# Cross-attention on 8 cores: row-half transposes next to the scores, contiguous loads on two queues, and a new order of stages

## The chip, the cores and the metric

The kernel runs on all 8 cores of one Trainium2 chip. Each core computes 128 rows of the output (4 cores for each of the 2 batches). No core talks to another. The metric is the device time of the slowest core, in microseconds (us).

## The reference, cut to what matters

```python
# hidden (2, 512, 256), context (2, 1024, 256), 16 heads of 64, all fp32
var = mean(hidden ** 2, axis=-1)
normed = hidden * rsqrt(var + 1e-6) * norm_w
q = split_heads(normed @ wq)            # wq, wk, wv: 256 x 1024
k = split_heads(context @ wk)
v = split_heads(context @ wv)
scores = einsum('bhqd,bhkd->bhqk', q, k)          # no scale
attn = softmax(scores)
ctx = einsum('bhqk,bhkd->bhqd', attn, v)
out = hidden + ctx.reshape(b, 512, 1024) @ wo     # wo: 1024 x 256
```

## The kernel before, in words

One core has 128 queries (Q), 1024 keys (KV), 16 heads of 64 columns. The heads are taken in 8 pairs t = 0 to 7; a pair fills 128 partitions.

**Split products.** Context, wk, wv, wo, queries, keys and the attention result are each held as a high part (a cast, made by ScalarE) and a low part (the difference, made by VectorE or GpSimd, the engine POOL). A product of two of them is three matmuls for each 128 rows of contraction: high-high, high-low, low-high (`SPLIT`). The contraction over D = 256 has two chunks, so a key or values product is six matmuls for one output tile. The query product uses plain fp32 with x not split, and so do the transposes and the product of probabilities and values.

**Loads.** All loads are issued by SyncE's queue (SP), in the order wk 0, context quarters 0 and 1, wv 0 and 1, x, the norm weights, context quarters 2 and 3, wq 0 and so on. The context comes in four quarters of 256 keys, wv in four column groups of 256, wk in the groups `WK_GROUPS`.

**The stages.** One list, `plan`, written out by hand, sets the order on TensorE, ScalarE and VectorE alike. Each engine walks through the whole list and executes in order what is its part of each entry. An entry is one of these:
- `("wk", i)`, `("c", i)`, `("wv", g)`, `("wo", i)`, `("x",)`: split a load. ScalarE casts (for x: squares and sums), VectorE or POOL subtracts. For x, POOL makes the reciprocal root (two steps) and VectorE scales x.
- `X`: transpose x. VectorE multiplies it by the norm weights. `Q`: queries of four pairs. `K`, t, half: keys of pair t, 512 of them. `V`: values of some columns for one or two tiles of 128 keys; ScalarE copies them out of PSUM.
- `S`, t: scores of both heads of a pair into their own PSUM banks. Each head uses 64 rows of the array, and the two heads' matmuls alternate. VectorE then takes the maxima. `E`, h: exponential by ScalarE. `N`, h: VectorE normalises the probabilities.
- `T`, h, half: transpose four of the head's eight key tiles (128 x 128 each) into one bank; ScalarE copies the bank to `probs_T`.
- `PV`, t: probabilities times values, eight key tiles for each of two heads in turns. It waits for the copy of the first four tiles at tile 0 and for that of the other four at tile 4. ScalarE and VectorE split the result.
- `O`, `OM`, `OL`: the output product of tiles 0 to 5, of 6, and of 7; then the residual is added and the result stored.

**Banks.** PSUM has four banks for the scores and four (`AUX`) for all other units, which take them in turn. TensorE begins a unit when the unit that had the bank before is freed. The bank of `O` is held to the end.

**The order before.** At the start, all four context quarters and wv 0 and 1 are split ahead of the copy of any values unit in the list. The first values units cover two column groups at once (512 columns, one key tile). In a round t, the list has PV(t-1), keys of pair t+1, splits of weights, the transposes of head 2t, one values unit, the transposes of head 2t+1, then the scores and softmax of pair t+1.

Lines: L283 casts the context, L290, L293 and L297 the weights wk, wv and wo. L286 squares x, L230 and L233 are POOL's two steps, L359 scales x, L368 multiplies by the norm weights. L326 is every difference made by VectorE. L278 copies values and transposed probabilities. L261 casts keys. L398 is the split product of keys and values, L432 the query product, L484 the transposes of probabilities, L473 the scores, L495 PV, L407 the output product, L414 the warm-up.

Of the kernel before, what the change touches and what calls it, by code (L numbers as in the profile page):

```python
# [7 lines left out]
def cross_attention_program(nc, x, nw_in, ctx_in, wq, wk, wv, wo, out):  # L8
# [5 lines left out]
    fp32 = mybir.dt.float32  # L14
# [5 lines left out]
    P = 128  # L20
    Q, D = x.shape
    DC = D // P
    BANK = 512
    KQ, KW = ctx_in.shape[1], ctx_in.shape[3]
# [3 lines left out]
    NT = wk.shape[1]  # L28
# [3 lines left out]
    VQ, VW = wv.shape[1], wv.shape[3]  # L32
    EPS = 1e-6
    WARM_UP = 8
    NA = 4
    WK_GROUPS = [(0, 1), (1, 2), (2, 5), (5, NT)]
    WV_FIRST = 2
# [3 lines left out]
    with ctx:  # L41
# [3 lines left out]
        def sem(name):  # L45
# [3 lines left out]
        xres = sb("xres", [P, D], fp32)  # L49
        nw = sb("nw", [P, DC], fp32)  # L50
# [35 lines left out]
        ld_nw = sem("ld_nw")  # L86
# [21 lines left out]
        aux_free = [sem(f"aux_free{i}") for i in range(NA)]  # L108
# [26 lines left out]
        SPLITS = {1: [("wk", 3)], 2: [("wv", 3)], 4: [("wo", 0)], 5: [("wo", 1)]}  # L135
        Q1_SLOT = 2
        V_PER_SLOT = [0, 1, 1, 1, 1, 2, 2]
        for t in range(NT):
            T = [[("T", 2 * t + j, i) for i in range(KH)] for j in range(2)]
            K = [("K", t + 1, i) for i in range(KH)]  # L140
            scores = ("S", t + 1)
            softmax = [("E", 2 * t + 2), ("E", 2 * t + 3), ("N", 2 * t + 2), ("N", 2 * t + 3)]
            if t == 0:
                plan += [*T[0], v_first[7], *T[1], scores, *softmax]
            elif t < NT - 1:
                V = [v_rest.pop(0) for _ in range(V_PER_SLOT[t])]
                plan += [("PV", t - 1), *([("Q", 1)] if t == Q1_SLOT else []), *V[:-1], *K, *SPLITS.get(t, []),
                         *T[0], V[-1], *T[1], scores, *softmax]
            else:
                plan += [("PV", t - 1), ("O",), *T[0], *T[1], ("OM",), ("PV", t), ("OL",)]  # L150
# [6 lines left out]
        held = number("O")  # L157
        others = [(held + 1 + m) % NA for m in range(NA - 1)]
        BANKS = [n % NA if n <= held else others[(n - held - 1) % (NA - 1)] for n in range(len(UNITS))]

        def bank(n):
            return AUX[BANKS[n]]

# [16 lines left out]

        block = ctx.enter_context(nc.Block())

        @block.sync
        def _(sp):
            def load_c(i):
                sp.dma_start(c_raw[:, i], ctx_in[:, i]).then_inc(ld_c[i], 16)  # L186

            def load_wk(i):
                a, b = WK_GROUPS[i]
                sp.dma_start(wk_raw[:, a:b], wk[:, a:b]).then_inc(ld_wk[i], 16)  # L190

            def load_wv(i):
                sp.dma_start(wv_raw[:, i], wv[:, i]).then_inc(ld_wv[i], 16)

            def load_wq(i):
                tiles = slice(BANK // Q * i, BANK // Q * (i + 1))
                sp.dma_start(wq_raw[:, tiles], wq[:, tiles]).then_inc(ld_wq[i], 16)
# [12 lines left out]
            load_wk(1)  # L210
            load_wk(2)
            load_wv(2)
            load_wq(1)
            load_wk(3)
            load_wv(3)
            sp.dma_start(wo_raw[:], wo).then_inc(ld_wo, 16)
            sp.wait_ge(o_done, 1)
            sp.dma_start(out, osb[:]).then_inc(st_out, 16)
            sp.wait_ge(st_out, 16)

        @block.gpsimd
        def _(pool):
# [16 lines left out]
            for what, *i in [u for u in plan if u[0] in ("wk", "wv", "wo")]:  # L239
# [5 lines left out]
                elif what == "wv" and i >= WV_FIRST:  # L245
# [8 lines left out]
        def _(act):  # L254
            def keys_hi(t, h):
# [24 lines left out]
            for what, *i in plan:  # L280
# [3 lines left out]
                elif what == "x":  # L284
                    act.wait_ge(ld_x, 16)
                    nc.scalar.activation(square[:], xres[:], ACT.Square, accum_out=ssq[:]).then_inc(sq_done, 1)  # L286
# [17 lines left out]
                elif what == "V":  # L304
                    g, groups, k, tiles = i
                    n = number("V", *i)
                    evacuate(n, v[:, k:k + tiles, VW * g:VW * (g + groups)],
                             bank(n).rearrange("p (k m) -> p k m", k=tiles))
                elif what == "T":
# [5 lines left out]
                    tiles = slice(KT // KH * half, KT // KH * (half + 1))  # L315
                    evacuate(n, probs_T[:, t % 2, j, tiles], bank(n).rearrange("p (k q) -> p k q", q=Q))
# [7 lines left out]
        def _(dve):  # L324
# [23 lines left out]
            for what, *i in plan:  # L348
# [7 lines left out]
                elif what == "x":  # L356

                    dve.wait_ge(rstd_done, 1)
                    nc.vector.tensor_scalar(xn[:], xres[:], rstd[:, 0:1], None, ALU.mult).then_inc(xn_done, 1)  # L359
                elif what == "wv" and i[0] < WV_FIRST:  # L360
                    dve.wait_ge(wv_hi, i[0] + 1)
                    lo(wv_hl[:, 1, i[0]], wv_raw[:, i[0]], wv_hl[:, 0, i[0]]).then_inc(wv_lo[i[0]], 1)
                elif what == "X":
                    n = number("X")
                    dve.wait_ge(*ready(n))
                    dve.wait_ge(ld_nw, 16)
# [19 lines left out]
                elif what == "OL":  # L386
                    n = number("O")
                    dve.wait_ge(aux_ready, len(UNITS) + 1)
                    nc.vector.tensor_tensor(osb[:], bank(n)[:, 0:D], xres[:], ALU.add).then_inc(o_done, 1)  # L389

        @block.tensor
        def _(pe):
# [8 lines left out]
            def output(tiles, n):  # L401
                for t in tiles:
                    pe.wait_ge(*freed(number("PV", t)))
                    if (t, t + 1) in [(a, a + 1) for a, _ in WO_GROUPS]:
# [5 lines left out]


# [4 lines left out]
            for what, *i in plan:  # L416
# [9 lines left out]
                elif what == "Q":  # L426
# [7 lines left out]
                    last.then_inc(aux_ready, 1)  # L434
                elif what == "K":
                    t, h = i
                    if h == 0:
                        pe.wait_ge(wk_lo[group_of(WK_GROUPS, t)], 1)
                    dst = bank(n).rearrange("p (g k) -> p g k", k=KW)
                    per = KQ // KH  # L440
                    for m in range(per if t == 0 else 1):
                        if t == 0:
                            pe.wait_ge(c_lo, per * h + m + 1)
                            part = slice(m, m + 1)
                        else:
                            part = slice(0, per)
                        last = split_product(dst[:, part], lambda l, c: wk_hl[:, l, t, c],
# [94 lines left out]
```

## Time and profile before

| | |
|---|---|
| median of 3 runs | 114.18 us (112.5 to 115.72) |
| the profiled execution | 113.26 us |
| its span, slowest core (core 5) | 111.5 us |
| spans of the 8 cores | 109.3 to 111.5 us |
| mean granted clock of the 8 cores | 0.959 to 1.000 |
| data moved by a core | 5.62 MB |

Busy time is the time in which an engine executes at least one instruction. PE is TensorE's matmuls; PEld its weight loads, which overlap them. The chain of waits is followed back from the last instruction: at each step to what released it, or to the instruction ahead of it on its engine. The granted clock of TensorE is given as a share: 1.00 is 2.4 GHz and 0.50 is 1.2 GHz. Times inside the span count from its start.

### The profile page before, as it was taken

The numbers are of one execution on the slowest core, as the hardware profiler recorded it, in microseconds if no ns is written. First come the engines' busy times: TensorE is split into PE (matmuls) and PEld (weight loads), VectorE is DVE, ScalarE is ACT, GpSimd is POOL, SyncE is SP. The second block draws the span as 40 slices with busy tenths as digits, with TensorE's granted clock in tenths as the row PEclk, the third lists the DMA queues.
The fourth block names the chain that finished last, engine by engine and source line by source line (L and its number), as shares of the span: only waits on it lengthen the run. The fifth ranks groups of instructions, "written<-read, shape, count | busy, mean of one in ns | idle before, by whom it ended". The sixth has DMA issues, their size and how long they took to land.

```text
span 111.5 us, 1971 instructions; the slowest of 8 cores (109.3 to 111.5 us)
## 1 busy us (share of the span) xinstructions
PE 102.0 (91%) x806; PEld 87.3 (78%) x806; DVE 52.9 (47%) x85; ACT 65.1 (58%) x123; POOL 13.3 (12%) x16
## 2 busy tenths in 40 slices
PE   4835499999999999999999999999999999999970
PEld 4724478968887789798978887897989798979960
DVE  0122770229540784388229807843862386238311
ACT  4133834365966379384847763793849384728610
POOL 2000300251130005100400000044004300000000
PEclk9996559999999999999999999999999999999999
DMA  2889999900000000000000000000000000000001
GB/s 62 112 129 295 329 272 345 376 15 0 0 0 0 0 0 6 0 3 0 3 6 0 0 0 6 0 0 0 0 6 0 0 0 0 0 6 0 0 0 47
DMA packets 2600, 5.62 MB, mean 50 GB/s; under 512 B 416, under 2 KB 928, under 8 KB 2464
## 3 DMA queue, kind: packets, MB, share of 16 engines
q1 hardware_dynamic: 2592, 5.51, 17.2%
q8 instruction: 6, 0.10, 0.4%
q14 instruction: 2, 0.02, 0.1%
HBM read 5.37 MB, written 0.13 MB: 49 GB/s over the span
## 4 chain that ended last, share of the span: by engine, by line
PE 86%; DMA 8%; DVE 1%; SPq 1%; issue 1%; ACT 1%
PE ps L398 41%; PE ps L495 14%; PE ps L484 13%; PE ps L473 11%; DMA wv_raw<-wv 8%; PE ps L432 3%; PE ps L407 3%; SPq L186 1%; DVE wv_hl L326 1%; ACT wv_hl L293 1%; PE ps L424 0%; DVE osb L389 0%; SPq L190 0%; DVE ctx_hl L326 0%; ACT ctx_hl L321 0%
## 5 line engine op out<-in xcount | busy, mean ns | idle before, releaser
L377 DVE TENSOR_REDUCE minus_max<-ps 128x1 f32<-128x1024 f32 x16 | 18.8, 1219 | 27.3 <-PE ps L473 27.3
L398 PE MATMUL ps<-wv_hl,c_hl 128*128 128x256 f32 (+1 forms) x144 | 27.5, 340 | 1.6 <-DVE wv_hl L326 1.6
L273 ACT ACTIVATE probs<-ps,minus_max 128x1024 f32<-128x1024 f32 x16 | 17.9, 1118 | 17.2 <-DVE minus_max L377 17.2
L398 PE MATMUL ps<-c_hl,wk_hl 128*128 128x512 f32 (+1 forms) x108 | 25.0, 381 | 3.1 <-DVE c_hl L326 3.1
L398 PEld LDWEIGHTS ps<-wv_hl,c_hl 128*128 128x128 f32 x144 | 21.7, 198 | 4.4 <-DVE wv_hl L326 1.8
L398 PEld LDWEIGHTS ps<-c_hl,wk_hl 128*128 128x128 f32 x108 | 18.9, 196 | 7.1 <-issue 2.8
L278 ACT COPY probs_T<-ps 128x512 f32<-128x512 f32 x32 | 17.2, 600 | 1.0 <-PE ps L484 1.0
L484 PE MATMUL ps<-ident,probs 128*128 128x128 f32 x128 | 16.5, 273 | 0.0
L495 PEld LDWEIGHTS ps<-probs_T,v 128*64 128x64 f32 x256 | 13.8, 137 | 2.7 <-issue 2.5
L495 PE MATMUL ps<-probs_T,v 128*64 128x128 f32 x256 | 15.8, 276 | 0.0
L484 PEld LDWEIGHTS ps<-ident,probs 128*128 128x128 f32 x128 | 14.6, 140 | 1.1
L326 DVE TENSOR_TENSOR k_hl<-ps,k_hl 128x512 fp32r<-128x512 f32 x16 | 11.0, 689 | 6.0 <-ACT k_hl L261 5.8
L261 ACT CAST k_hl<-ps 128x512 fp32r<-128x512 f32 x16 | 9.4, 591 | 7.2 <-PE ps L398 7.1
L473 PE MATMUL ps<-k_hl,q_hl 64*128 64x512 f32 x96 | 13.3, 408 | 0.0
L278 ACT COPY v<-ps 128x512 f32<-128x512 f32 x16 | 9.4, 592 | 6.7 <-PE ps L398 6.6
L345 DVE TENSOR_SCALAR probs<-probs,rec 128x1024 f32<-128x1024 f32 x16 | 12.1, 754 | 0.6
L473 PEld LDWEIGHTS ps<-k_hl,q_hl 64*128 64x128 f32 x96 | 8.4, 184 | 3.0 <-issue 1.5
L236 POOL TENSOR_TENSOR wo_hl<-wo_raw,wo_hl 128x1024 fp32r<-128x1024 f32 x2 | 4.8, 2386 | 27.1 <-ACT wo_hl L297 27.1
L236 POOL TENSOR_TENSOR wk_hl<-wk_raw,wk_hl 128x768 fp32r<-128x768 f32 (+1 forms) x3 | 4.4, 1465 | 21.2 <-ACT wk_hl L290 21.2
L414 PE MATMUL ps<-ident 128*128 128x128 f32 x16 | 3.8, 431 | 1.5 <-POOL ident L226 1.5
L283 ACT CAST c_hl<-c_raw 128x512 fp32r<-128x512 f32 x4 | 2.5, 618 | 4.3 <-DMA c_raw<-ctx 4.3
L414 PEld LDWEIGHTS ps<-ident 128*128 128x128 f32 x16 | 3.5, 330 | 1.5 <-POOL ident L226 1.5
(34 smaller groups left out, 47.3 us busy)
## 6 DMA issues: line engine op xcount, KB each, us to landing
c_raw<-ctx SPq DMA_DIRECT2D x4, 256.0 KB, 6.1
wv_raw<-wv SPq DMA_DIRECT2D x4, 256.0 KB, 8.5
wq_raw<-wq SPq DMA_DIRECT2D x2, 512.0 KB, 8.0
wo_raw<-wo SPq DMA_DIRECT2D x1, 1024.0 KB, 10.8
wk_raw<-wk SPq DMA_DIRECT2D x2, 384.0 KB, 8.7
wk_raw<-wk SPq DMA_DIRECT2D x2, 128.0 KB, 5.1
xres<-x SPq DMA_DIRECT2D x1, 128.0 KB, 8.4
out<-osb SPq DMA_DIRECT2D x1, 128.0 KB, 1.7
```

The costliest lines, as they stand in the source:

```text
L236: nc.gpsimd.tensor_tensor(dst, raw, hi.bitcast(fp32), ALU.subtract).then_inc(done, 1)
L261: nc.scalar.copy(k_hl[:, 0, t % 2, cols], bank(n)).then_inc(k_hi, 1)
L273: nc.scalar.activation(probs[:, h % 2], S[h % 2].rearrange("p b k -> p (b k)"), ACT.Exp, bias=minus_max[:, h:h + 1], accum_out=den[:, h:h ...
L278: nc.scalar.copy(dst, src).then_inc(aux_free[BANKS[n]], 1)
L326: return nc.vector.tensor_tensor(dst, raw, hi.bitcast(fp32), ALU.subtract)
L345: nc.vector.tensor_scalar(probs[:, h % 2], probs[:, h % 2], rec[:, h:h + 1], None, ALU.mult).then_inc(pn_ready, 1)
L377: nc.vector.tensor_reduce(minus_max[:, h:h + 1], S[h % 2].rearrange("p b k -> p (b k)"), AX.X, ALU.max, negate=True).then_inc(max_done, 1)
L398: last = mm(dst, lhs(l, c), rhs(r, c), start=(m == 0), stop=(m == len(terms) - 1))
L414: mm(AUX[NA - 1][:, 0:P], ident[:], ident[:], start=True, stop=True)
L473: last = mm(S[j][:, half], q_hl[rows(j), l, t], k_hl[rows(j), r, t % 2, BANK * half:BANK * half + BANK], start=(m == 0), stop=(m == len(SP ...
L484: last = nc.tensor.transpose(bank(n)[:, Q * m:Q * m + Q], probs[:, h % 2, P * k:P * k + P], ident[:])
L495: last = mm(bank(n)[rows(j), 0:Q], v[:, k, P * t + DK * j:P * t + DK * j + DK], probs_T[:, t % 2, j, k], start=(k == 0), stop=(k == KT - 1))
```

## The change

The transposes: head by head, each of the eight key tiles is transposed as two matmuls, one for the upper and one for the lower 64 queries, on 64 rows of the array each. The two go to two banks. All four units of a pair stand in a row in the list, directly ahead of the scores. PV waits for both copies of a head at key tile 0. The start: keys of pair 0 are made in two parts (`KP` is the first quarter of a half), and the splits of the context stand between products and their copies. Values units always cover one column group and two key tiles. The transposes of the last head and the last PV use other banks. The loads: every load reads one contiguous block of memory; wk 0, wv 0 and x with the norm weights in the same tensor are issued from ScalarE's queue after a table load written out ahead of them, the rest from SP. The warm-up has 9 products instead of 8. The splits of wv 1 are made by POOL instead of VectorE.

```diff
-        v_first = [("V", 0, WV_FIRST, k, 1) for k in range(KT)]
-        v_rest = [("V", g, 1, k, 2) for g in range(WV_FIRST, VQ) for k in range(0, KT, 2)]
-        plan = [("wk", 0), ("c", 0), ("c", 1), *(("wv", g) for g in range(WV_FIRST)), ("x",), ("c", 2), ("c", 3),
-                ("K", 0, 0), v_first[0], ("X",), v_first[1], v_first[2], ("wk", 1), ("Q", 0), ("K", 0, 1), ("wk", 2),
-                v_first[3], ("S", 0), ("E", 0), ("E", 1), ("N", 0), ("N", 1), v_first[4], v_first[5],
-                ("wv", 2), ("K", 1, 0), ("K", 1, 1), v_first[6]]
...
+        def V(g, *tiles):
+            return [("V", g, k) for k in tiles]
+
+        def T(t):
+            return [("T", 2 * t + j, i) for j in range(2) for i in range(KH)]
+
+        def softmax(t):
+            return [("S", t), ("E", 2 * t), ("E", 2 * t + 1), ("N", 2 * t), ("N", 2 * t + 1)]
...
+        plan = [("wk", 0), ("c", 0), ("KP", 0), ("wv", 0), *V(0, 0), ("c", 1), ("K", 0, 0), *V(0, 2), ("x",), ("c", 2),
+                ("KP", 1), *V(0, 4), ("c", 3), ("K", 0, 1), ("X",), ("Q", 0), ("wk", 1), *V(0, 6), ("wv", 1),
+                *softmax(0), *K(1), *V(1, 0, 2), ("wk", 2), *T(0), *softmax(1),
+                ("PV", 0), *K(2), *V(1, 4), ("wv", 2), *T(1), *softmax(2),
+                ("PV", 1), *K(3), ("Q", 1), *V(1, 6), ("wk", 3), *T(2), *softmax(3),
+                ("PV", 2), *K(4), *V(2, 0, 2), ("wv", 3), *T(3), *softmax(4),
+                ("PV", 3), *K(5), *V(2, 4, 6), ("wo", 0), *T(4), *softmax(5),
+                ("PV", 4), *K(6), *V(3, 0, 2), ("wo", 1), *T(5), *softmax(6),
+                ("PV", 5), *K(7), *V(3, 4, 6), *T(6), *softmax(7),
+                ("PV", 6), ("O",), *T(7), ("OM",), ("PV", 7), ("OL",)]
...
-        held = number("O")
-        others = [(held + 1 + m) % NA for m in range(NA - 1)]
-        BANKS = [n % NA if n <= held else others[(n - held - 1) % (NA - 1)] for n in range(len(UNITS))]
+        last = number("T", NH - 1, 0)
+        BANKS = [n % NA for n in range(last)] + [NA, NA + 1, last % NA]
...
-            load_wk(0)
-            load_c(0)
-            load_c(1)
-            for i in range(WV_FIRST):
-                load_wv(i)
-            sp.dma_start(xres[:], x).then_inc(ld_x, 16)
-            with nc.allow_non_contiguous_dma(reason="256 scales, two on each partition"):
-                sp.dma_start(nw[:], nw_in).then_inc(ld_nw, 16)
-            load_c(2)
-            load_c(3)
+            for i in range(KQ):
+                load_c(i)
...
+            nc.scalar.preload_act_table(ACT.Exp)
+            load_wk(act, 0)
+            load_wv(act, 0)
+            act.dma_start(x_and_nw[:], x_nw).then_inc(ld_x, 16)
...
-                    tiles = slice(KT // KH * half, KT // KH * (half + 1))
-                    evacuate(n, probs_T[:, t % 2, j, tiles], bank(n).rearrange("p (k q) -> p k q", q=Q))
+                    evacuate(n, probs_T[:, t % 2, j, :, rows(half)], bank(n).rearrange("p (k q) -> p k q", q=DK))
...
                     if half == 0:
-                        pe.wait_ge(pn_ready, h + 1)
-                    for m in range(KT // KH):
-                        k = KT // KH * half + m
-                        last = nc.tensor.transpose(bank(n)[:, Q * m:Q * m + Q], probs[:, h % 2, P * k:P * k + P], ident[:])
-                    last.then_inc(aux_ready, 1)
+
+                        continue
+                    pe.wait_ge(pn_ready, h + 1)
+                    for k in range(KT):
+                        for q in range(2):
+                            last = nc.tensor.transpose(bank(n - 1 + q)[:, DK * k:DK * k + DK],
+                                                       probs[rows(q), h % 2, P * k:P * k + P], ident[rows(q), rows(q)])
+                            if k == KT - 1:
+                                last.then_inc(aux_ready, 1)
...
-                            if k % (KT // KH) == 0:
-                                pe.wait_ge(*freed(number("T", 2 * t + j, k * KH // KT)))
+                            if k == 0:
+                                for half in range(KH):
+                                    pe.wait_ge(*freed(number("T", 2 * t + j, half)))
```

## Rows read from the trace of the kernel before

**Rows 1.** The page: busy time, and the chain's shares.
```profile
PE 102.0 (91%) x806; PEld 87.3 (78%) x806; DVE 52.9 (47%) x85; ACT 65.1 (58%) x123; POOL 13.3 (12%) x16
...
PE 86%; DMA 8%; DVE 1%; SPq 1%; issue 1%; ACT 1%
```

**Rows 2.** The chain in order of time: start us, us, what.
```profile
12.55 2.90 PE ps L398 x6
...
18.88 1.78 PE ps L432 x16
...
23.48 1.58 PE ps L473 x12
...
59.76 2.95 PE ps L398 x12
...
63.58 1.45 PE ps L398 x12
65.03 0.87 PE ps L484 x8
65.91 1.59 PE ps L473 x9
67.50 1.90 PE ps L495 x32
...
103.44 1.82 PE ps L484 x16
...
105.62 1.94 PE ps L495 x32
```

**Rows 3.** Groups by shape: busy us, mean ns | idle before.
```profile
L484 PEld LDWEIGHTS ps<-ident,probs 128*128 128x128 f32 x128 | 14.6, 140 | 1.1
...
L473 PEld LDWEIGHTS ps<-k_hl,q_hl 64*128 64x128 f32 x96 | 8.4, 184 | 3.0 <-issue 1.5
...
L326 DVE TENSOR_TENSOR c_hl<-c_raw,c_hl 128x512 fp32r<-128x512 f32 x4 | 2.7, 688 | 3.9 <-ACT c_hl L283 3.9
...
L283 ACT CAST c_hl<-c_raw 128x512 fp32r<-128x512 f32 x4 | 2.5, 618 | 4.3 <-DMA c_raw<-ctx 4.3
...
L297 ACT CAST wo_hl<-wo_raw 128x1024 fp32r<-128x1024 f32 x2 | 2.1, 1050 | 0.0
...
L290 ACT CAST wk_hl<-wk_raw 128x768 fp32r<-128x768 f32 x2 | 1.7, 837 | 0.0
```

**Rows 4.** The timeline, a round and the end: start us, us, engine, line.
```profile
72.86 1.05 ACT L297 CAST wo_hl<-wo_raw 128x1024 fp32r<-128x1024 f32 x1
...
73.81 1.08 ACT L278 COPY probs_T<-ps 128x512 f32<-128x512 f32 x2
...
74.76 0.61 ACT L278 COPY v<-ps 128x512 f32<-128x512 f32 x1
75.24 1.11 ACT L278 COPY probs_T<-ps 128x512 f32<-128x512 f32 x2
...
103.97 2.05 ACT L278 COPY probs_T<-ps 128x512 f32<-128x512 f32 x4 [0.96 <-PE ps L484]
```

**Rows 5.** The timeline of the start, its loads and x.
```profile
3.50 2.79 SPq L206 DMA_DIRECT2D nw<-norm_w  x1
...
11.61 0.41 ACT L286 ACTIVATE square<-xres 128x256 f32<-128x256 f32 x1
...
13.44 1.29 DVE L326 TENSOR_TENSOR c_hl<-c_raw,c_hl 128x512 fp32r<-128x512 f32 x2
...
15.91 0.61 DVE L368 TENSOR_SCALAR xnT<-ps,nw 128x128 f32<-128x128 f32 x2 [0.59 <-PE ps L424]
```

**Rows 6.** Windows: stretch, busy of PE, PEld, DVE, ACT, POOL; clock, DMA, GB/s.
```profile
0.00:6.00 6.00, 3.78 (x16) 3.49 (x16) 0.43 (x1) 1.87 (x3) 0.72 (x7) 1.00 0.56 88
6.00:8.00 2.00, 0.70 (x6) 0.73 (x6) 0.69 (x1) 0.47 (x2) 0.00 (x0) 1.00 0.87 133
9.40:16.40 7.00, 5.44 (x16) 4.38 (x17) 3.93 (x8) 3.92 (x8) 0.86 (x2) 0.51 0.98 305
```

More of the change, by code:

```diff
@@ L20, in cross_attention_program @@
     P = 128
-    Q, D = x.shape
+    Q, D = out.shape
     DC = D // P
     BANK = 512
-    KQ, KW = ctx_in.shape[1], ctx_in.shape[3]
+    KQ, KW = ctx_in.shape[0], ctx_in.shape[2] // DC
     KV = KQ * KW
@@ L107, in cross_attention_program @@
         aux_ready = sem("aux_ready")
[L108 removed]
+        aux_free = [sem(f"aux_free{i}") for i in range(NA + KH)]
         q_hi = sem("q_hi")
@@ L304, in _ @@
                 elif what == "V":
[L305 to L308, printed above, removed]
+                    g, k = i
+                    evacuate(number("V", g, k), v[:, k:k + 2, VW * g:VW * (g + 1)],
+                             bank(number("V", g, k)).rearrange("p (k m) -> p k m", k=2))
                 elif what == "T":
@@ L409, in output, with keys @@
                 return last
+            def keys(t, h, first, quarters):
+                part = slice(first, first + quarters)
+                return split_product(bank(number("K", t, h)).rearrange("p (g k) -> p g k", k=KW)[:, part],
+                                     lambda l, c: wk_hl[:, l, t, c],
+                                     lambda r, c: c_hl[:, r, KQ // KH * h + part.start:KQ // KH * h + part.stop, c], DC)
             pe.wait_ge(const, 2)
@@ L434, in _ @@
                     last.then_inc(aux_ready, 1)
+                elif what == "KP":
+                    h = i[0]
+                    if before(number("K", 0, h)) is not None:
+                        pe.wait_ge(*freed(before(number("K", 0, h))))
+                    pe.wait_ge(wk_lo[0], 1)
+                    pe.wait_ge(c_lo, KQ // KH * h + 1)
+                    keys(0, h, 0, 1)
                 elif what == "K":
                     t, h = i
-                    if h == 0:
+                    if t == 0:
+                        pe.wait_ge(c_lo, KQ // KH * (h + 1))
+                        keys(0, h, 1, 1).then_inc(aux_ready, 1)
+                    else:
                         pe.wait_ge(wk_lo[group_of(WK_GROUPS, t)], 1)
[L439 to L447, printed above, removed]
-                                             lambda r, c: c_hl[:, r, per * h + part.start:per * h + part.stop, c], DC)
-                    last.then_inc(aux_ready, 1)
+                        keys(t, h, 0, KQ // KH).then_inc(aux_ready, 1)
                 elif what == "V":
-                    g, groups, first, tiles = i
+                    g, first = i
                     if first == 0:
-                        for group in range(g, g + groups):
-                            pe.wait_ge(wv_lo[group], 1)
-                    for m in range(tiles):
+                        pe.wait_ge(wv_lo[g], 1)
+                    for m in range(2):
                         group, k = divmod(first + m, KW // P)
@@ L520, in by_columns, with by_groups @@
     def by_columns(w, width):
-        return np.ascontiguousarray(w.reshape(D // P, P, w.shape[1] // width, width).transpose(1, 2, 0, 3))
+        return np.ascontiguousarray(w.reshape(D // P, P, w.shape[1] // width, width).transpose(2, 1, 0, 3)).reshape(
+            w.shape[1] // width, P, D // P * width)
+    def by_groups(w, groups):
+        tiles = by_columns(w, P)
+        return np.concatenate([tiles[a:b].transpose(1, 0, 2).ravel() for a, b in groups])
+    BANK = 512
     shared = {
-        "norm_w": np.ascontiguousarray(nw.reshape(D // P, P).T),
-        "wq": by_columns(wq, P),
-        "wk": by_columns(wk, P),
+        "wq": by_groups(wq, [(i, i + BANK // ROWS) for i in range(0, INNER // P, BANK // ROWS)]).reshape(
+            INNER * ROWS // P // BANK, P, -1),
+        "wk": by_groups(wk, WK_GROUPS),
         "wv": by_columns(wv, VW),
```

93 lines of the change are left out of this document (40 added, 53 removed).

## The prediction

> **What bounds the kernel now.** I read the page first. TensorE is busy for 91% of the span and makes up 86% of the chain that ended last; a load makes up 8% [rows 1]. So nearly every microsecond is either matmul work or the start. The chain in order of time shows where each lies [rows 2]: a load of values weights is waited for at the start, products run from 12.55 us, the first scores start at 23.48 us, and from there to the last probabilities-times-values product (PV) at 107.56 us one TensorE group follows another with no idle row between them. A round of this steady part is PV 1.90 us, keys 2.95, a transpose group 0.87, values 1.45, a transpose group 0.87, scores 1.59: 9.63 us. VectorE and ScalarE are hidden there. The reader should see that any new wait of TensorE after 23.48 us is paid in full.
>
> The sum is made against the profiled execution: 113.26 us, of which 111.5 are its span and 1.8 lie around it. The median of the runs shown, 114.18, is 0.9 above it.
>
> **Transposes, the gain and its taker.** Before, a head has 8 transposes of 128 rows and 128 columns, 0.87 us [rows 2]; two heads and the scores take 0.87 + 0.87 + 1.59 = 3.33 us. Now a head has 8 pairs, each of two row halves with 64 moving columns. If a pair costs half of an old transpose, a head takes 0.44 us. The upper bound is PV, the other group whose half-array instructions run side by side: 32 in 1.90 us, 59 ns each, so 16 take 0.95 us. I take 0.95, since PV is the nearest narrow row. Transposes and scores together are then 2 x 0.95 + 1.59 = 3.49 us, with 0.44 they are 2.47.
>
> The price of the loads could be higher. Weight loads of the scores, also 64 rows by 128 columns, are 96 of 184 ns but only 8.4 us busy, so they overlap in pairs; the transposes' 128 loads of 140 ns are 14.6 us busy [rows 3]. The Trainium skill ("TensorE: Matmul & The Clock Gate", on LDWEIGHTS) says that the time of a weight load goes by its columns and that fewer rows make it no shorter. The scores' row agrees as to one load (184 ns), and the same page's overlap of different row groups agrees with the pairs. What serial loads would cost is a rival below.
>
> What really sets the round is ScalarE, because of order. Before, a V copy stood between the two heads' transposes, and PV could begin on the first key tiles. Now all transposes stand together behind the last values product, and PV waits at its first key tile for all four copies. In ScalarE's order stand, after the last values product ends: 0.2 us to the copy's start (at the end the first copy starts at 103.97, 0.1 after 103.44 + 0.44 [rows 2, 4]; I take 0.2 where ScalarE must be woken), the values copy at a spacing of 0.5, the split cast c, then four probability copies, 2.1, then 0.05. The spacing comes from four copies in 2.05 us, and from the values copy at 74.76 followed by the next at 75.24 [rows 4]. The cast of 1024 elements takes 0.95 to the next start (72.86 to 73.81) [rows 4]; by the durations 1050, 837 and 618 ns (a context quarter has 512 too) [rows 3] I take 0.75 for 768 elements and 0.54 for 512. So PV starts 2.85 + c after the values product: 3.39, 3.60 or 3.80 us, against 3.33 before and against the 3.49 of TensorE's own work. Rounds 0 and 2 carry a cast of 768: +0.27 each. Rounds 1 and 3 carry 512: max(3.39, 3.49), +0.16 each. Rounds 4 and 5 carry 1024: +0.47 each. Round 6 carries none: +0.16. At the end nothing covers the copies: transposes start at 103.44 and PV at 105.62, 2.18 us later, with three output products between [rows 2]; now 0.95 + 0.2 + 2.1 + 0.05 = 3.30, +1.12. Sum **+3.1 us**; with transposes at 0.44 us a head it is 1.6 - 0.5 + 0.6 = +1.7. A faster transpose is thus worth 1.4 us, not the 7 that 16 x 0.43 would promise.
>
> **The start.** Here the new order matters most. ScalarE executes its list in order, and the list has the copy of V(0,0) ahead of the cast of the second context quarter, the copy of V(0,2) and x's square ahead of the third, the copy of V(0,4) ahead of the fourth. Before, all four casts stood ahead of every copy. After each values product TensorE's next group needs the quarter that ScalarE has not yet cast. Each wait, counted from the product's end:
> - second quarter: 0.2, copy 0.5, cast 0.62, VectorE's difference 0.69 [rows 3], starts 0.1: 2.1 us.
> - third: 0.2 and 0.5 as before; then square, two POOL steps, x's scaling and only then the difference on VectorE. From the square at 11.61 to the end of the difference at 13.44 + 0.69 is 2.5 us [rows 5]. Sum 3.3 with starts.
> - fourth: 2.1, like the second.
> - the first query product waits for the scaled transpose of x, which VectorE does behind the lower half of K(0,1): 0.2, cast 0.62, difference 0.69 (as rows 3 of the same size), two multiplications 0.61 [rows 5], with starts 2.15 us.
> Together 9.65 us of idle TensorE. Its work from V(0,0) to the first scores is four values units of 1.45, three key halves of 0.73 (six of 256 columns, half of 1.45), and 1.78 of queries [rows 2]: 9.8 us. The first scores thus stand 19.5 us after the start of V(0,0) at full clock. Before it was 23.48 - 12.55 = 10.9.
>
> When does V(0,0) start? It needs the first quarter and the first values weights, 256 KB each. Two queues share the rings, so about 768 KB must land. The profiled core moved 88 GB/s in 0 to 6 us (528 KB) and 133 GB/s in 6 to 8 us (794 KB in all), then 305 [rows 6]. As before, they land at 7.8 us and V(0,0) starts at 7.8 + 0.62 + 0.69 and starts = 9.2. If contiguous rows reach 305 GB/s from about 1.5 us, they land at 4.0; then the warm-up sets the time: 3.78 us for 8 products [rows 6], so 4.25 for 9, to 5.75, and 0.73 of key product behind it: 6.5 us. No row says whether the slow first 8 us come from the layout, so I take the middle, 7.9. Both ends stay in the range.
>
> The clock: the granted mean is 0.51 in 9.4 to 16.4 us, that is the 1.2 GHz level, after TensorE had been idle for 2.2 us of 0 to 6 and 1.3 us of 6 to 8 [rows 6]. New idle stretches of 2.1 and 3.3 us invite that again. Bounds: nothing, or all 9.8 us of work at half clock, +9.8. I take V(0,0), the rest of K(0,0), part of V(0,2) (2.5 us) and, after the wait of 3.3, K(0,1)'s first half and V(0,4) (2.2): +4.7. First scores at 7.9 + 19.5 + 4.7 = 32.1, **+8.6 us**. Ends: 6.5 + 19.5 = 26.0, +2.5; and 9.2 + 19.5 + 9.8 = 38.5, +15.0.
>
> **Edits at nothing.** The table load only moves to the head of ScalarE. Its three load issues stand where ScalarE waits for its first load anyway; if they waited for the table load to end, V(0,0) would be later, inside its bounds. The ninth warm-up product, 0.47 us, is hidden while the loads land later than 4.4 us and is in the 6.5 above. The norm weights' separate load, which held SP for 2.79 us ahead of two context quarters [rows 5], is gone; these two quarters are now needed far later than they land, so it gives nothing. The second values split moves from VectorE to POOL and takes longer there: covered by the scores and K(1), 1.59 + 2.95 = 4.5 us. Values units of 12 x 256 columns cost what 6 x 512 did (1.45 against half of 2.95). Bank waits: each transposes' bank was last used three groups before or more, and its reader is done; the output's bank is held as before.
>
> Sum: 113.26 + 8.6 + 3.1 = **125 us**.
>
> **Rivals.**
> 1. The start goes well: early loads, full clock. 113.3 + 2.5 + 1.7 to 3.1 = 117.5 to 118.9. For it: the queue reached 305 GB/s a little later, and the clock was 1.00 to 8 us although TensorE idled in part of it [rows 6]. 0.20.
> 2. The clock stays at half until the first scores: 131. For it: TensorE would be idle half of that time, and it was at half for 7 us with 5.44 us busy [rows 6]. 0.20.
> 3. The two halves' loads run one after the other: 16 loads at the old spacing of 0.109 us, 1.74 a head, 3.49 + 1.59 = 5.08 against 3.33, +14 over eight pairs in place of 3.1: 136 us. It decides once a pair takes over 0.13 us. Against it: the scores' overlapping loads [rows 3]. 0.04. The Trainium skill ("TensorE: Matmul & The Clock Gate", on LDWEIGHTS) leads here if nothing overlaps.
> 4. Faster: the copies do not bind, and seven rounds give back 3.33 - 2.47 = 0.86 each, 6.0 us: 113.3 + 2.5 - 6.0 = 110 us. It decides where four copies and the cast fit into 2.47 us after the values product, so below 0.25 us a copy; all copies of this shape take 0.5 [rows 4]. 0.04.
> 5. The waits at the start are mostly covered and the rounds cost nothing: 112 to 116. I know no row for it. 0.05.
> My forecast has the rest, 0.47, from 119 to 130.
>
> About 2% is what a measurement here can tell from no change. Slower by more: 0.91; within: 0.05; faster: 0.04. The range of 118 to 131 leaves out rivals 3 to 5 and the edges.
>
> **What would show it.** In the timeline: ScalarE's second context cast right behind the first V copy, and three idle stretches of TensorE near 2, 3 and 2 us before the first scores, which start at 26 to 38 us. In the steady part: PV waiting for ScalarE's probs_T copies, most where the output weights are cast; transpose groups of 0.44 to 0.95 us. In the windows: clock near 0.5 in the start. Wrong would be: casts that land ahead of the copies, scores by 25 us, or no wait of PV for copies.

## The result: slower by 13%, and the profile after

The changed kernel takes 128.78 us (median of 5 runs, 126.90 to 129.35) against 113.42 for the kernel before (5 runs, 112.22 to 115.72). The ratio is 1.131, 95% interval 1.120 to 1.141. Some executions of any of these kernels fall in a slower state, mostly with one half of the cores behind the other; the ratios compare the rest, so they can differ a little from the quotient of the medians. The profiled execution took 128.24 us, with a span of 126.5 us on its slowest core; before it was 113.26 and 111.5.

The chain of waits in order of time gives the split at once (start us, us, what). Lines are those of the changed kernel: L397 is the product of keys and values, L436 queries, L475 scores, L488 transposes, L502 PV.

```profile
22.32 3.77 PE ps L397 x18
...
26.11 0.59 ACT v L278
26.69 0.53 ACT c_hl L283
...
27.24 0.70 DVE c_hl L324
...
30.30 0.61 DVE xnT L367 x2
...
31.05 3.76 PE ps L436 x16
...
37.02 1.59 PE ps L475 x8
...
110.50 0.64 PE ps L488 x16
...
111.23 0.71 PE ps L488 x16
111.94 1.45 PE ps L475 x12
113.39 1.98 PE ps L502 x32
```

The first scores start at 37.02 us; they started at 23.48 [rows 2]. From there to the end of the span it is 89.5 us, before it was 88.0. So 13.5 of the 15.0 us were lost before the first scores and 1.5 behind them. The split is the same on the other cores: the median of the eight first scores went from 22.1 to 35.5 us, and what lies behind them from 88.1 to 89.5. In the start the chain now runs through ScalarE and VectorE: values copy (L278), context cast (L283), context difference (L324), one behind the other between two TensorE groups. Before there was no such row between 12.55 and 107.56 us. The query group, 3.76 us, is the one of 1.78 in [rows 2]: the same 16 matmuls at half clock.

The windows of the changed kernel (busy us of PE, PEld, DVE, ACT, POOL; clock; DMA; GB/s), with the start from the first values product to the first scores in one row:

```profile
6.00:10.00 4.00, 0.95 (x6) 0.77 (x6) 1.31 (x2) 0.62 (x1) 0.00 (x0) 0.90 0.94 279
10.10:37.00 26.90, 18.02 (x86) 16.85 (x86) 4.93 (x9) 5.77 (x12) 1.48 (x3) 0.64 0.37 123
37.00:124.00 87.00, 83.48 (x877) 71.36 (x876) 45.25 (x72) 56.89 (x107) 12.31 (x7) 1.00 0.01 2
```

The start lasted 26.9 us. TensorE was busy for 18.0 of them and idle for 8.9, at a mean granted clock of 0.64; behind it the clock is 1.00. The same stretch before, from 12.55 to 23.48 us, took 10.9 us, all of them busy, at a mean clock of 0.83. So it grew by 16.0 us, 8.9 of waits and 7.1 of longer matmul work, and the first values product came 2.45 us earlier: that leaves the 13.5.

The timeline of the same start shows one such wait in full:

```profile
10.10 2.93 PE L397 MATMUL ps<-wv_hl,c_hl 128*128 128x256 f32 x12 [2.34 <-DVE wv_hl L324]
13.06 0.59 ACT L278 COPY v<-ps 128x512 f32<-128x512 f32 x1 [3.75 <-PE ps L397]
13.55 0.62 ACT L283 CAST c_hl<-c_raw 128x512 fp32r<-128x512 f32 x1
14.20 0.69 DVE L324 TENSOR_TENSOR c_hl<-c_raw,c_hl 128x512 fp32r<-128x512 f32 x1 [4.16 <-ACT c_hl L283]
14.95 1.65 PE L397 MATMUL ps<-c_hl,wk_hl 128*128 128x256 f32 x6 [1.92 <-DVE c_hl L324]
...
22.32 1.19 PE L397 MATMUL ps<-c_hl,wk_hl 128*128 128x256 f32 x6 [3.16 <-DVE c_hl L324]
...
28.08 0.96 PE L397 MATMUL ps<-c_hl,wk_hl 128*128 128x256 f32 x6 [2.01 <-DVE c_hl L324]
...
31.05 3.76 PE L436 MATMUL ps<-xnT,wq_raw 128*128 128x128 f32 x16 [1.79 <-DVE xnT L367]
```

The number in brackets is TensorE's idle time before the group. ScalarE had been idle for 3.75 us when it made the copy at 13.06; its list did not let it cast the quarter in that time. The data was there: the four context loads were issued by 2.1 us and took at most 8.2 us to land. The four waits are 1.92, 3.16, 2.01 and 1.79 us.

In the rounds, the transposes did become cheaper, 0.64 and 0.71 us a head against 0.87, and ScalarE took most of it. Round 4 of the changed kernel:

```profile
87.61 1.50 PE L488 MATMUL ps<-ident,probs 64*128 64x64 f32 x32
87.72 0.59 ACT L278 COPY v<-ps 128x512 f32<-128x512 f32 x1 [0.85 <-PE ps L397]
88.20 1.05 ACT L297 CAST wo_hl<-wo_raw 128x1024 fp32r<-128x1024 f32 x1
...
89.16 2.05 ACT L278 COPY probs_T<-ps 128x512 f32<-128x512 f32 x4
...
91.34 0.88 PE L502 MATMUL ps<-probs_T,v 128*64 128x128 f32 x12 [0.41 <-ACT probs_T L278]
```

In the chain, the first head's transposes run from 87.68 to 88.32 us, so its two copies could start then; the first of the four starts at 89.16, behind the cast of the output weights. Two of PV's instructions get through at 90.50 us, the other 30 start at 91.34.

### The profile page after: what moved, and what is told of

The parts are those of the page before. It is cut to its first block, busy times and chain, and to the rows that moved or that the text cites. A ratio compares the mean times of both kernels' runs of the same rounds, so it can differ in the third digit from the quotient of the medians.

```text
span 126.5 us, 2339 instructions; the slowest of 8 cores (121.7 to 126.5 us)
## 1 busy us (share of the span) xinstructions
PE 106.7 (84%) x984; PEld 92.9 (73%) x984; DVE 52.3 (41%) x84; ACT 65.5 (52%) x123; POOL 14.5 (11%) x17
## 4 chain that ended last, share of the span: by engine, by line
PE 66%; issue 19%; ACT 10%; DVE 2%; POOL 1%; POOLq 0%; DVEq 0%; ACTq 0%
PE ps L397 35%; PE ps L502 13%; ACT probs_T L278 7%; PE ps L488 6%; PE ps L475 5%; PE ps L436 4%; PE ps L406 2%; ACT v L278 1%; DVE c_hl L324 1%; ACT wk_hl L290 1%; DVE xnT L367 0%; ACT k_hl L261 0%; POOL rstd L228 0%; ACT c_hl L283 0%; DVE osb L388 0%
## 5 line engine op out<-in xcount | busy, mean ns | idle before, releaser
L397 PE MATMUL ps<-c_hl,wk_hl 128*128 128x512 f32 (+1 forms) x108 | 25.9, 388 | 8.2 <-DVE c_hl L324 8.2
L397 PE MATMUL ps<-wv_hl,c_hl 128*128 128x256 f32 x192 | 29.4, 315 | 2.3 <-DVE wv_hl L324 2.3
L397 PEld LDWEIGHTS ps<-wv_hl,c_hl 128*128 128x128 f32 x192 | 28.6, 224 | 3.0 <-DVE wv_hl L324 2.5
L397 PEld LDWEIGHTS ps<-c_hl,wk_hl 128*128 128x128 f32 x108 | 19.1, 197 | 13.6 <-issue 7.1
L278 ACT COPY v<-ps 128x512 f32<-128x512 f32 x16 | 9.4, 589 | 21.7 <-PE ps L397 21.7
L502 PE MATMUL ps<-probs_T,v 128*64 128x128 f32 x256 | 18.6, 276 | 2.1 <-ACT probs_T L278 2.1
L502 PEld LDWEIGHTS ps<-probs_T,v 128*64 128x64 f32 x256 | 15.2, 137 | 6.3 <-issue 4.2
L278 ACT COPY probs_T<-ps 128x512 f32<-128x512 f32 x32 | 16.4, 604 | 1.4 <-PE ps L488 1.3
L324 DVE TENSOR_TENSOR k_hl<-ps,k_hl 128x512 fp32r<-128x512 f32 x16 | 10.9, 689 | 8.2 <-ACT k_hl L261 8.2
L475 PE MATMUL ps<-k_hl,q_hl 64*128 64x512 f32 x96 | 13.3, 404 | 0.0
L488 PE MATMUL ps<-ident,probs 64*128 64x64 f32 x256 | 11.1, 227 | 0.6
L488 PEld LDWEIGHTS ps<-ident,probs 64*128 64x128 f32 x256 | 9.3, 139 | 2.4 <-issue 1.4
L475 PEld LDWEIGHTS ps<-k_hl,q_hl 64*128 64x128 f32 x96 | 9.4, 186 | 0.7
L436 PE MATMUL ps<-xnT,wq_raw 128*128 128x128 f32 x32 | 5.7, 352 | 1.8 <-DVE xnT L367 1.8
L436 PEld LDWEIGHTS ps<-xnT,wq_raw 128*128 128x128 f32 x32 | 5.4, 261 | 2.1 <-issue 2.0
L324 DVE TENSOR_TENSOR c_hl<-c_raw,c_hl 128x512 fp32r<-128x512 f32 x4 | 2.8, 691 | 9.3 <-ACT c_hl L283 9.2
## 6 DMA issues: line engine op xcount, KB each, us to landing
wq_raw<-wq SPq DMA_DIRECT2D x2, 512.0 KB, 10.7
```

What stands on the lines that cost most here:

```text
L278: nc.scalar.copy(dst, src).then_inc(aux_free[BANKS[n]], 1)
L324: return nc.vector.tensor_tensor(dst, raw, hi.bitcast(fp32), ALU.subtract)
L397: last = mm(dst, lhs(l, c), rhs(r, c), start=(m == 0), stop=(m == len(terms) - 1))
L436: last = mm(bank(n)[:, Q * m:Q * m + Q], wq_raw[:, BANK // Q * i[0] + m, c], xnT[:, c], start=(c == 0), stop=(c == DC - 1))
L475: last = mm(S[j][:, half], q_hl[rows(j), l, t], k_hl[rows(j), r, t % 2, BANK * half:BANK * half + BANK], start=(m == 0), stop=(m == len(SP ...
L488: last = nc.tensor.transpose(bank(n - 1 + q)[:, DK * k:DK * k + DK], probs[rows(q), h % 2, P * k:P * k + P], ident[rows(q), rows(q)])
```

## The experiments

Nine kernels were run. Ratios are to the kernel before, measured beside each.

**Casts ahead of the copies, in the start alone.**

```diff
-  ("wv", 0), *V(0, 0), ("c", 1), ("K", 0, 0), *V(0, 2), ("x",), ("c", 2), ("KP", 1), *V(0, 4), ("c", 3), ("K", 0, 1),
+  ("wv", 0), ("c", 1), *V(0, 0), ("K", 0, 0), ("x",), ("c", 2), *V(0, 2), ("KP", 1), ("c", 3), *V(0, 4), ("K", 0, 1),
```

> Edit: in the start of the changed kernel's list, the splits of context quarters 1, 2 and 3 (and x) stand ahead of the copy of the values product that was ahead of them; TensorE's own order, the loads and the rounds stay. Theory A (ScalarE's order makes the start wait): the three waits of 2.1, 3.3 and 2.1 us go. First scores at about 10.1 + 9.8 + 2.2 + some 3.5 of half clock = 25.5 us instead of 37.0, time about 128.5 - 11.5 = 117. Theory B (the new loads bring the data later or in a worse order, the order only hides it): TensorE still waits for the quarters, first scores later than 33 us, time 125 or more. Theory C (the half clock is the main cost and comes from the loads' start): first scores near 30 us, 121.

Measured 117.18 us, ratio 1.032 (1.020 to 1.044). Four entries moved in a list gave back 11.6 us. First scores at 26.19 us on the slowest core; the rounds are as they were, 89.4 to 89.6 us from there to the end on every core. On that core 1.5 us of the gain is an earlier first values product (8.63 us against 10.10, with the same loads); the stretch from there to the first scores went from 26.9 to 17.5 us, and by the medians of the eight cores from 26.2 to 15.5. The timeline has the quarter's cast ahead of the copy, and no bracket of idle time on TensorE's next group:

```profile
7.76 0.61 ACT L283 CAST c_hl<-c_raw 128x512 fp32r<-128x512 f32 x1
...
8.63 2.93 PE L397 MATMUL ps<-wv_hl,c_hl 128*128 128x256 f32 x12 [0.52 <-DVE wv_hl L324]
...
11.36 1.48 PE L397 MATMUL ps<-c_hl,wk_hl 128*128 128x256 f32 x6
11.60 0.59 ACT L278 COPY v<-ps 128x512 f32<-128x512 f32 x1 [3.23 <-PE ps L397]
...
16.00 0.95 PE L397 MATMUL ps<-c_hl,wk_hl 128*128 128x256 f32 x6 [0.97 <-DVE c_hl L324]
...
21.11 3.65 PE L436 MATMUL ps<-xnT,wq_raw 128*128 128x128 f32 x16 [1.79 <-DVE xnT L367]
```

The data had landed: theory B falls. Not all of the waits went. The waits for the second and the fourth quarter are gone; that for the third, behind x, is 0.97 us on this core and up to 1.73 on others; that for the query product is still 1.79.

**The loads undone, in the changed kernel.** The edit puts back the strided arrays and the load block of before:

```diff
-            load_wk(act, 0)
-            load_wv(act, 0)
-            act.dma_start(x_and_nw[:], x_nw).then_inc(ld_x, 16)
...
+            load_wk(0)
+            load_c(0)
+            load_c(1)
+            for i in range(2):
+                load_wv(i)
...
```

> Edit: the changed kernel with the loads of before (strided rows, all on SP, in the order of before, x and the norm weights apart); order of stages, transposes and table load stay. Theory A: the loads matter only to the start of V(0,0), which was at 10.1 us and was at 12.5 before; the waits behind it stay. Time 128 to 131. Theory B: the time falls to 115 to 120.

Measured 130.81 us, ratio 1.155 (1.146 to 1.164): 2 us more than the changed kernel. On its slowest core V(0,0) starts at 11.51 us (10.10 with the new loads) and the first scores at 39.60, and the four waits are 1.92, 3.16, 2.01 and 1.58 us. By the medians of the eight cores V(0,0) starts at 10.7 us against 8.9. The loads are not what cost the time.

**The halves alone, in the kernel before.** Three edits only: the transposes, the layout of their copies, and PV's waits.

```diff
-                    for m in range(KT // KH):
-                        k = KT // KH * half + m
-                        last = nc.tensor.transpose(bank(n)[:, Q * m:Q * m + Q], probs[:, h % 2, P * k:P * k + P], ident[:])
+                    for k in range(KT):
+                        for q in range(2):
+                            last = nc.tensor.transpose(bank(n - 1 + q)[:, DK * k:DK * k + DK],
+                                                       probs[rows(q), h % 2, P * k:P * k + P], ident[rows(q), rows(q)])
```

> Edit: the kernel before with the row-half transposes alone (list, loads, banks of before; PV waits for both copies of a head at its first key tile). In the changed kernel 16 row-half transposes took 0.64 to 0.71 us against 0.87 for the 8 full ones. Theory A (ScalarE's copies take the gain only where a cast stands between): the second head's copies end about 1.3 us after its transposes, the scores take 1.45 to 1.6, so PV does not wait: 16 x 0.2 = 3 us less, minus about 0.7 at the end: 111 us, ratio 0.98. Rival D (changing between full-array and half-array tiles costs about 0.2 us each, and now there are two more such changes in a round): no gain, 113 to 114.

Measured 112.17 us, ratio 0.986 (0.980 to 0.992), that is 1.6 us less; 2.3 were expected. The chain of one round and of the end (here L484 is the transposes, L472 the scores, L498 PV, L406 the output):

```profile
65.30 0.64 PE ps L484 x16
65.94 1.44 PE ps L472 x12
67.38 1.90 PE ps L498 x32
...
72.29 0.71 PE ps L484 x16
73.00 1.62 PE ps L397 x12
74.62 0.64 PE ps L484 x16
...
102.15 0.69 PE ps L484 x16
...
103.56 0.73 PE ps L484 x16
104.29 1.07 ACT probs_T L278 x2
...
105.49 1.95 PE ps L498 x30
```

PV does not wait in the rounds. Scores behind transposes take 1.44 instead of 1.59 us, but the values product behind transposes takes 1.62 instead of 1.45: these two groups take about 0.15 more when the one ahead of them used the array in another shape, and where the groups stand moves that price without removing it. It is not a price of every group: the transposes themselves take 0.64 us behind a full-array product and 0.71 behind other transposes in the changed kernel. So rival D is right that there is a price and wrong that it eats the gain. At the end it is 3.34 us from the start of the last pair's transposes to PV, 2.18 before [rows 2]: that is what the full wait at PV's first tile costs where nothing covers it.

**The splits of weights ahead of the values products, in rounds 0 to 5.**

```diff
-                ("PV", 3), *K(5), *V(2, 4, 6), ("wo", 0), *T(4), *softmax(5),
+                ("PV", 3), *K(5), ("wo", 0), *V(2, 4, 6), *T(4), *softmax(5),
```

> Edit: the changed kernel with the splits of weights in rounds 0 to 5 moved ahead of the values units in the list; start, loads and transposes stay. Theory A (in the rounds PV waits for copies that stand behind a cast on ScalarE): from the end of the values product to PV it is 3.6 us in rounds 0, 2, 4 and 5 and becomes about 2.9, rounds 1 and 3 give 0.3 each: 3 to 3.5 us less, about 125 us. Rival (the copies wait for transposes and the values copy anyway, the cast is covered): no change, 128.

Measured 124.67 us (median of 5 runs; no interval was given for its ratio), 4.1 less than the changed kernel. Some 1 us of it is an earlier start in its runs: its slowest core has the first scores at 35.67 and ends at 122.0, so 86.3 us lie behind them, against 89.5 in the changed kernel: 3.2 us, as expected, and the same within 0.2 us on every core. The same round 4:

```profile
84.65 1.50 PE L488 MATMUL ps<-ident,probs 64*128 64x64 f32 x32
84.76 0.59 ACT L278 COPY v<-ps 128x512 f32<-128x512 f32 x1 [0.85 <-PE ps L397]
85.45 2.06 ACT L278 COPY probs_T<-ps 128x512 f32<-128x512 f32 x4
85.94 1.67 PE L475 MATMUL ps<-k_hl,q_hl 64*128 64x512 f32 x12
87.53 1.72 PE L502 MATMUL ps<-probs_T,v 128*64 128x128 f32 x26
```

The copies now follow the values copy, and PV follows the scores without a wait: 2.88 us from the first transpose to PV, where PV's bulk came after 3.73 (87.61 to 91.34).

**Fillers: the clock by itself.** In the changed kernel, TensorE multiplies the identity, unread, where it waits in the start; the warm-up has 11 products instead of 9.

```diff
+            FILL = {("KP", 0): 8, ("V", 0, 0): 7, ("V", 0, 2): 12, ("V", 0, 4): 7, ("X",): 6}
+                    for _ in range(FILL.get(previous, 0)):
+                        mm(S[1][:, 1, 0:P], ident[:], ident[:], start=True, stop=True)
```

> Edit: the changed kernel with matmuls that nobody reads in TensorE's waits of the start (11 warm-up products instead of 9, then 8, 7, 12, 7 and 6 products of the identity behind KP(0), V(0,0), V(0,2), V(0,4) and X, into a scores' bank that is not yet used); nothing else is moved. Theory C (of the lost start, the half clock is a part of its own): the clock stays at 2.4 GHz, V and query groups of 12 and 16 matmuls take 1.45 and 1.8 us instead of 2.7 and 3.75, the waits stay, first scores near 30 us instead of 37, time 128.5 - 7 = 121.5. Rival: the clock falls all the same, or the fillers only push the work back: 128 or more.

Measured 120.66 us, ratio 1.068 (1.055 to 1.082): 8.1 us less with every wait still there. The window from 6 to 30 us of its slowest core (columns as above):

```profile
6.00:30.00 24.00, 22.25 (x181) 21.27 (x182) 5.62 (x10) 7.16 (x15) 1.47 (x3) 1.00 0.56 182
```

The timeline of the same core, with the fillers (L425) behind V(0,2), the group after them, and the queries (L442):

```profile
15.09 2.84 PE L425 MATMUL ps<-ident 128*128 128x128 f32 x24
18.41 0.95 PE L397 MATMUL ps<-c_hl,wk_hl 128*128 128x256 f32 x6 [0.48 <-DVE c_hl L324]
...
25.76 2.02 PE L442 MATMUL ps<-xnT,wq_raw 128*128 128x128 f32 x16 [0.45 <-DVE xnT L367]
```

The granted clock is 1.00 all through, and the first scores start at 29.20 us. V(0,0) starts at 9.23, 0.9 us earlier than in the changed kernel's profile, so the stretch between them is 20.0 us instead of 26.9. The half clock thus cost about 7 us (6.3 by the medians of the eight cores), and it went when TensorE's waits were filled; the waits themselves, 8.9 us, are the other part.

**The loads alone, in the kernel before.** List, transposes and warm-up of before; wk 0, wv 0, wv 1 and x from ScalarE's queue, the rest from SP, all contiguous.

```diff
+            nc.scalar.preload_act_table(ACT.Exp)
+            load_wk(act, 0)
+            load_wv(act, 0)
+            load_wv(act, 1)
+            act.dma_start(x_and_nw[:], x_nw).then_inc(ld_x, 16)
```

> Edit: the kernel before with the loads alone changed (contiguous, table load and wk 0, wv 0, wv 1, x from ScalarE's queue, the rest from SP; list, transposes and warm-up of before). Theory A: the loads are the good part of the start: against the changed kernel with its loads undone it was 2 us, so here the first values product starts 1 to 3 us earlier than 12 us, time 110.5 to 112.5, ratio 0.975 to 0.99. Rival: what is gained in landing is lost in TensorE's clock or in a later quarter: ratio 1.00.

Measured 113.29 us, ratio 1.003 (0.997 to 1.010). Here my expectation failed and the rival was right. On the slowest core of its profile the first values product starts at 10.22 us, 2.3 earlier than before, and the first scores at 23.79, against 23.48. By the medians of the eight cores it is 10.4 against 11.4 us, and 21.7 against 22.1. The window of that core says what became of it:

```profile
10.00:24.00 14.00, 12.92 (x56) 10.31 (x58) 4.19 (x9) 6.06 (x13) 1.64 (x4) 0.70 0.71 241
```

And two rows of its timeline:

```profile
12.03 0.42 ACT L286 ACTIVATE square<-x_and_nw 128x256 f32<-128x256 f32 x1 [2.63 <-DMA x_and_nw<-x]
...
14.32 4.87 PE L399 MATMUL ps<-wv_hl,c_hl 128*128 128x512 f32 x12
```

ScalarE waits 2.63 us for x, the fourth load of its queue, with two context quarters' casts behind it, and the mean clock is 0.70. Here an earlier first product is worth nothing while the next data and the clock are not there; which of the two takes more was not separated.

**Loads and halves together, in the order of before.** The edits of the two kernels above.

> Edit: the kernel before with both the new loads (as in e7_loads_only) and the row-half transposes (as in e3_halves_only), in the order of before. Theory A: the two add up, since one works before the first scores and one after: ratio 0.986 times that of the loads, about 0.965 to 0.975, near 110 us. Rival: they share a bound (copies or the banks), ratio that of the better one.

Measured 111.34 us, ratio 0.984 (0.971 to 0.996), the ratio of the halves alone. The sum held (0.986 times 1.003 is 0.989, inside the interval); the factor of the loads was not what I had expected.

**Both orders mended.**

```diff
-        plan = [("wk", 0), ("c", 0), ("KP", 0), ("wv", 0), *V(0, 0), ("c", 1), ("K", 0, 0), *V(0, 2), ("x",), ("c", 2),
-                ("KP", 1), *V(0, 4), ("c", 3), ("K", 0, 1), ("X",), ("Q", 0), ("wk", 1), *V(0, 6), ("wv", 1),
...
+        plan = [("wk", 0), ("c", 0), ("KP", 0), ("wv", 0), ("c", 1), ("x",), ("c", 2), *V(0, 0), ("K", 0, 0), ("c", 3), *V(0, 2),
+                ("KP", 1), *V(0, 4), ("X",), ("K", 0, 1), ("Q", 0), ("wk", 1), *V(0, 6), ("wv", 1),
...
```

The splits of wk, wv and wo in rounds 0 to 5 stand ahead of the values products as above.

> Edit: the changed kernel with both orders mended: the splits of the weights ahead of the values units in rounds 0 to 5, and in the start the splits of x and of context quarters 1 and 2 ahead of the copy of V(0,0), quarter 3 ahead of the copy of V(0,2), X ahead of K(0,1). Theory A (both costs are ScalarE's order and add up): the first scores come at 23 to 24 us (26.2 with the casts alone ahead, minus 1.1 us of the wait for quarter 2 and about 1.8 of the wait for the query product), and the rounds give 3.3: 117.2 - 2.9 - 3.3 = 111 us, ratio 0.98. Rival: the start is then bound by the loads or by half clock, first scores at 25 us or later, 113 to 114, no gain over the kernel before.

Measured 110.44 us, ratio 0.973 (0.957 to 0.989). First scores at 22.71 us on the slowest core, where 23 to 24 was expected, and 86.5 us behind them. All that the change meant to use (halves, two queues, first products in halves) is in it; only the places of the splits, and of x's transpose, differ. It is 18 us faster than the changed kernel.

**The same with a filler in the longest wait that is left.** 11 warm-up products instead of 9, and 8 behind KP(0).

```diff
+                    for _ in range(8 if h == 0 else 0):
+                        mm(S[1][:, 1, 0:P], ident[:], ident[:], start=True, stop=True)
```

> Edit: e5_both_orders with 11 warm-up products instead of 9 and 8 products of the identity that nobody reads behind KP(0), where TensorE waits for the first values weights. Theory C (the half clock in the start comes from that idle stretch alone, the rest of the start is dense now): V(0,0), the rest of K(0,0) and V(0,2) took 2.9, 1.5 and 2.1 us, together some 2.5 us over full clock; they take 1.45, 0.75 and 1.45, the first scores come at 20.5 us instead of 22.7, ratio 0.955 to 0.96. Rival: the clock falls all the same or the fillers delay V(0,0) where the loads land early: ratio 0.97 to 0.98 as for e5_both_orders.

Measured 108.61 us, ratio 0.959 (0.954 to 0.965): the fastest of all by its median, 4% ahead of the kernel before; the interval overlaps that of the kernel without the filler. In the timeline of its slowest core the first values product takes 1.68 us instead of 2.93, and the first scores are at 20.07 us:

```profile
8.37 1.68 PE L397 MATMUL ps<-wv_hl,c_hl 128*128 128x256 f32 x12
9.88 0.88 PE L397 MATMUL ps<-c_hl,wk_hl 128*128 128x256 f32 x6
```

Without the filler, the first of these groups is, on its slowest core:

```profile
10.00 2.93 PE L397 MATMUL ps<-wv_hl,c_hl 128*128 128x256 f32 x12 [2.48 <-DVE wv_hl L324]
```

The fillers fill 1.95 us in which TensorE had nothing to do. The first scores come 2.6 us earlier than without them, but 1.6 of that is the values weights landing earlier on this core (V(0,0) at 8.37 us against 10.00), which no filler can do. From V(0,0) to the first scores it is 11.7 us against 12.7 on the slowest cores and 10.7 against 11.9 by the medians of the eight: about 1 us is the clock's. Expected were 2.5 us of shorter matmul work; on the slowest core a wait of 0.99 us remains ahead of the next key products, where ScalarE had waited 2.28 us for x.

## Why the prediction was right, and which terms were not

The direction, the cause and the place held: the time lay in the range, 3.8 us above the forecast. That it came so near is in part luck, since two misses of opposite sign stand in the sum: the start cost 13.5 us where 8.6 were forecast, and the rounds 1.5 where 3.1 were forecast. Step by step:

**The waits of the start.** Forecast 2.1, 3.3, 2.1 and 2.15 us, 9.65 in all; TensorE was idle for 1.92, 3.16, 2.01 and 1.79, 8.9 in all. Each was 0.1 to 0.4 us shorter than forecast. Most of it is the 0.2 us that I took for waking ScalarE: the product ends at 13.03 us and the copy starts at 13.06. Moving the casts ahead took the first and the third wait away and shortened the second; the fourth went only when x's transpose stood ahead of K(0,1), in the kernel with both orders mended.

**The clock.** Here the step was mis-sized. I took +4.7 us; the window from 10.10 to 37.00 has 18.0 us busy for work that takes 9.8 at full clock, some 0.7 more with the ends of its groups, so the half clock cost about 7.5; the run with the fillers gives 6.9. That run also bears out the sum without the clock: 19.5 us forecast from V(0,0) to the first scores, 20.0 measured. I had let the clock come back behind V(0,4) for good. It did come back, for the key products at 28.08 us (0.96 us for six), but behind the next wait, of 1.8 us, the query group ran at half (3.76 us). Such a wait does not always do this. In the changed kernel it stands behind 1.2 us of work, and all eight cores ran the queries at half. With the casts ahead of the copies the same wait of 1.79 us stands behind 3.3 us of work, and there the query group took 3.65 us on the slowest core and 2.02 on the seven others. The bound of 9.8 held.

**The start of V(0,0).** On the slowest core this step failed at its bound: 10.1 us, above the upper end of 9.2. Two more cores had 9.9; the other five had 8.3 to 9.0, inside the bounds. On the slowest core the values weights were cast at 8.70 us, not 7.8. The rate was not the reason: the core moved 157 GB/s in 0 to 6 us and 225 in 6 to 8, some 1390 KB by 8 us, more than the 88 and 133 GB/s before [rows 6] and nearly twice my 768 KB. By the rows, it was the share: with the context, wq and more issued on SP from 0.72 us on, 256 KB on ScalarE's queue needed 7.5 us to land, and wk 0, 128 KB, 4.2. My equal share of two queues was an assumption that no row showed, and it gave them too much. Undoing the loads made this start later (11.51), so the sign of the step was right.

**The rounds.** Forecast +3.1 us, measured +1.5. The mechanism is the one described; the term that was mis-sized is the transposes: 0.64 to 0.71 us a head where I took 0.95 from the PV row. A pair of halves takes 0.08 us, between the ends of 0.05 and 0.12. In rounds 2 and 4 it is 3.4 and 3.7 us from the values product to PV's bulk, forecast 3.60 and 3.80: the copies set it there. The faster transposes count where no long cast stands: 2.89 us from the first transpose to PV in round 6 (110.50 to 113.39), forecast 3.49. In rounds 1 and 3 PV starts as early but stalls within itself and takes 2.29 us instead of 1.98. At the end it is 2.93 us from transposes to PV, forecast 3.30, before 2.18. The measured +1.5 lies even a little under my lower bound of +1.7.

**The edits at nothing.** Table load, second queue's issues, the bigger values units and the banks show no row of their own in the chain. The statement that the dropped load of norm weights gains nothing agrees with the loads alone at 1.003, but that run does not isolate it.

**The rivals.** Serial loads of the two halves did not come: a head took 0.64 to 0.71 us, not 1.74, and 256 weight loads of 139 ns are 9.3 us busy in the groups by shape, 36 ns each. The Trainium skill ("TensorE: Matmul & The Clock Gate", The mechanism) lets a weight load overlap running matmuls only where the row group differs; the row agrees. Its section on LDWEIGHTS, by which fewer rows make a load no shorter, agrees too: 139 ns for 64 rows, 140 for 128 [rows 3]. The loss at half clock until the first scores (131 us) was the nearest rival. The time, 128.8 us, lies between it and the forecast of 125, and nearer to the rival.

```profile
L488 PEld LDWEIGHTS ps<-ident,probs 64*128 64x128 f32 x256 | 9.3, 139 | 2.4 <-issue 1.4
```

**What stays open.** That wv 0 landed late because the two queues share the engines was argued from rows; no run moved wv 0 between the queues. What the contiguous layout by itself is worth was not separated from the second queue.

## What to carry to other kernels

Where one written list orders all engines, read it once for each engine alone: an entry that copies a product out, placed ahead of an entry that prepares the next product's input, turns two engines into one chain, though each is idle half the time. A wait of TensorE costs more than its length when the clock falls with it; here 9 us of waits cost about 7 us more in clock. And a cheaper TensorE step pays only as far as the engine that empties its result is free at that moment: move other work of that engine ahead of it first.

## What the runs showed of the hardware

Row-half transposes of fp32, two at a time in 64 x 128 tiles with 64 moving columns, take 40 ns each (16 in 0.64 us), so a transposed 128 x 128 block costs 80 ns instead of 109. A weight load of 64 rows took 139 ns and one of 128 rows 140. Two kinds of group cost about 0.15 us more when the group ahead of them used the array in another shape: scores 1.59 us behind full transposes, 1.44 behind half ones; values 1.45 behind keys or full transposes, 1.62 behind half ones. At half clock the same 16 query matmuls took 3.76 us against 1.78. Unread matmuls in waits of 2 to 3 us held the granted clock at 1.00. A wait of 1.6 to 1.8 us behind 1.2 us of work was followed by the half clock on all eight cores, one of 1.79 us behind 3.3 us of work on one core of eight.
